# An image tower with a state space scan and experts: the order of all steps from a list scheduler, and the experts' linear bounds taken from PSUM

**Profile.** The page is one execution under the profiler, slowest core; times in us unless marked ns, Lnnn a source line. Parts: engine busy times, 40 slices in busy tenths (PEclk is TensorE's granted clock), DMA queues, the critical chain, the costliest instruction groups (busy, mean ns, idle before and its releaser), DMA issues.

```text
span 687.9 us, 10375 instructions
## 1 busy us (share of the span) xinstructions
PE 588.6 (86%) x3341; PEld 491.9 (72%) x3341; DVE 487.1 (71%) x937; ACT 276.9 (40%) x684; POOL 377.7 (55%) x437
## 2 busy tenths in 40 slices
PE   4866886978799988879999898999995989987996
PEld 3745775747688877658887776888873878866774
DVE  1146873899758689865967888897787875555664
ACT  1238563564434353433344444543331423222332
POOL 3323874946445456544754774675573664452664
PEclk8777597998899999999999997999997899997998
DMA  9960208550044233203432240453432453452872
GB/s 247 293 229 24 93 1 280 200 207 1 16 135 155 87 118 123 76 25 102 138 131 97 91 154 12 123 170 107 141 126 81 122 176 106 141 190 54 265 238 63
DMA packets 41826, 88.34 MB, mean 128 GB/s; under 512 B 9580, under 2 KB 34476, under 8 KB 35500
## 3 DMA queue, kind: packets, MB, share of 16 engines
q1 hardware_dynamic: 41772, 87.68, 39.5%
HBM read 77.24 MB, written 10.40 MB: 127 GB/s over the span
## 4 chain that ended last, share of the span: by engine, by line
PE 43%; DVE 25%; issue 10%; ACT 8%; DMA 6%; POOL 6%; SPq 2%; POOLq 0%; DVEq 0%; ACTq 0%
PE post L666 12%; PE pre L666 8%; DVE state L1161 7%; PE y_sum L666 7%; PE sums L666 6%; PE gate_up L666 5%; PE linear_up L666 5%; DMA w<-w_store 3%; DVE scratch L1281 3%; DVE fills L1152 3%; DVE scratch L1274 2%; ACT scratch L926 2%; ACT a_bar L926 2%; POOL scratch L1394 2%; PE fills L666 2%
## 5 line engine op out<-in xcount | busy, mean ns | idle before, releaser
L1375 POOL TENSOR_TENSOR read<-state,c_all 128x504 f32<-128x504 f32 (+1 forms) x120 | 143.3, 1197 | 115.1 <-DVE state L1161 78.1
L1394 POOL TENSOR_TENSOR scratch<-scratch 128x252 f32<-128x252 f32 (+1 forms) x120 | 83.7, 697 | 126.3 <-DVE scratch L1281 116.3
L1161 DVE TENSOR_TENSOR_SCAN state<-a_bar,fills 128x504 f32<-128x504 f32 (+1 forms) x120 | 132.9, 1107 | 6.4 <-ACT a_bar L926 1.5
L666 PE MATMUL y_sum<-read,ident 128*128 128x252 f32 (+1 forms) x480 | 133.2, 407 | 1.8 <-POOL read L1375 1.2
L926 ACT ACTIVATE scratch<-scratch 128x252 f32<-128x252 f32 (+1 forms) x120 | 47.4, 395 | 187.2 <-DVE scratch L1274 187.2
L666 PE MATMUL sums<-hid,w 128*128 128x252 f32 (+1 forms) x480 | 104.6, 379 | 8.3 <-POOL hid L1403 8.3
L926 ACT ACTIVATE a_bar<-dts,decay 128x245 f32<-128x245 f32 (+1 forms) x240 | 101.0, 470 | 13.2 <-DVE state L1161 13.2
L666 PEld LDWEIGHTS y_sum<-read,ident 128*128 128x128 f32 x480 | 93.4, 218 | 15.8 <-issue 4.8
L666 PE MATMUL gate_up<-t_high,w 128*128 128x252 f32 (+1 forms) x360 | 89.2, 318 | 15.7 <-DVE scratch L1274 10.2
L666 PE MATMUL linear_up<-t_high,w 128*128 128x252 f32 (+1 forms) x360 | 87.0, 312 | 9.1 <-ACT scratch L926 5.5
L1288 DVE SCALAR_TENSOR_TENSOR scratch<-scratch 128x252 f32<-128x252 f32 (+1 forms) x120 | 70.7, 589 | 33.7 <-ACT scratch L926 23.7
(11 more groups left out here) (167 smaller groups left out, 874.5 us busy)
## 6 DMA issues: line engine op xcount, KB each, us to landing
w<-w_store SPq DMA_DIRECT2D x40, 1152.0 KB, 5.5
route_rows<-mix_rows SPq DMA_DIRECT2D x192, 63.0 KB, 2.8
w_store<-w SPq DMA_DIRECT2D x8, 1152.0 KB, 5.1
scratch<-expert_w SPq DMA_DIRECT2D x16, 384.0 KB, 5.9
w<-expert_w SPq DMA_DIRECT2D x1, 2304.0 KB
route_rows<-mix_rows SPq DMA_DIRECT2D x48, 36.0 KB, 2.7
w_embed<-embed_w SPq DMA_DIRECT2D x3, 256.0 KB, 4.2
x_patch<-patches SPq DMA_DIRECT2D x1, 756.0 KB, 4.7
```

What stands on the lines that cost most here:

```text
L666: return nc.tensor.matmul(out, lhsT, rhs, start=start, stop=stop, skip_group_check=shared)
L1161: dve.tensor_tensor_scan(pair(state, i, c), pair(a_bar, i, c), pair(fills, i, c), 0.0, ALU.mult, ALU.add).then_inc(scanned.sem, 1)
L1375: pool.tensor_tensor(by_state(pair(read, i, c)), by_state(pair(state, i, c)), c_all[:, n:n + 2, 0:tok(c)], ALU.mult).then_inc(read_out.sem, 1)
L1394: pool.tensor_tensor(glu[:, 0:tok(c)], g_act[:, 0:tok(c)], l_clip[un % 2][:, 0:tok(c)], ALU.mult)\
```

**Starting point.**

- median of 3 runs: 692.45 us (690.57 to 695.71)
- the profiled execution: time, span: 689.67 us, 687.9 us
- TensorE matmul busy: 588.6 us, 86%
- VectorE busy: 487.1 us, 71%
- GpSimd busy: 377.7 us, 55%
- ScalarE busy: 276.9 us, 40%
- mean granted TensorE clock: 0.915
- chain that ended last: TensorE 43%, VectorE 25%, issue 10%, ScalarE 8%, DMA 6%, GpSimd 6%

**Task.**

```python
h = patches @ W + b                                  # 32 images x 36 tokens, 768 -> 192
x = layernorm(h)
z = rmsnorm(x) @ W_in.T;  z = z * sigmoid(rmsnorm(x) @ W_gate.T)
dt_in, Bm, Cm = split(z @ W_xproj.T);  dt = softplus(dt_in @ W_dt.T + b_dt)
s = scan(exp(dt * A), dt * z * Bm)                   # 384 channels x 16 states, along the 36 tokens
x = x + (sum_s(s * Cm) + D_skip * z) @ W_out.T
h = h + x + (silu(hf @ W_gate_ffn.T) * (hf @ W_up.T)) @ W_down.T     # hf = rmsnorm(x)
# experts, on x = layernorm(h), t = rmsnorm(x): 16 experts, top 4, all computed densely
g, l = split(t @ w1[e] + b1[e])
g = minimum(g, 7);  l = clip(l, -7, 7)
y[e] = (g * sigmoid(1.702 * g) * (l + 1)) @ w2[e] + b2[e]
h = h + x + sum_e(y[e] * softmax_of_top4[e])
```

**Modification.**

`schedule()` becomes a list scheduler. Each stream (first parts, scan, last parts, experts, splits of the weights) has its turns in a fixed order, and each turn has a place, counted in scan steps. Rough durations per step (`COST`), a hop of 0.12 us between engines and a model of when the engines come free give each candidate turn the time that TensorE and VectorE would idle for it; the turn with the lowest place plus 1.4 times that idle time is taken next. The embedding is handed out in six turns in place of three. In the experts VectorE reads the linear part from PSUM itself (bias and upper bound, `x_low`); the lower bound is taken in the product with the bounded gate (`x_gated`), and ScalarE computes tanh + 1 with a second activation (`x_one`), which GpSimd multiplies in.

```diff
-EMBED_PARTS = KP // 2
+EMBED_PARTS = KP
+FIRST_LOADS = KP // 2
...
-        first, second = [("x_gate", un)], [("x_linear", un), ("x_min", un), ("x_tanh", un)]
+        first, second = [("x_gate", un)], [("x_linear", un), ("x_min", un), ("x_tanh", un), ("x_one", un)]
         if un:
-            first += [("x_copy", un - 1), ("x_act", un - 1), ("x_clip", un - 1), ("x_glu", un - 1)]
+            first += [("x_low", un - 1), ("x_gated", un - 1), ("x_glu", un - 1)]
             second += [("x_scale", un - 1)]
         unit_turns += [first, second]
     last = UNITS - 1
-    unit_turns += [[("x_copy", last), ("x_act", last), ("x_clip", last), ("x_glu", last)], [("x_scale", last)]]
+    unit_turns += [[("x_low", last), ("x_gated", last), ("x_glu", last)], [("x_scale", last)]]
     turns = [[("x_logits", 0)], [("x_topk", 0)], [("x_exp", 0)] + unit_turns[0],
-             [("x_route", 0), ("x_min", 0), ("x_tanh", 0)], [("x_turn", 0)], [("x_mix", 0)],
+             [("x_route", 0), ("x_min", 0), ("x_tanh", 0), ("x_one", 0)], [("x_turn", 0)], [("x_mix", 0)],
              [("x_linear", 0)], [("x_start", 0)]] + unit_turns[2:]
...
+def rests_on(c, step, i):
+
+    if step in ("x_gate", "x_linear", "x_min", "x_tanh", "x_one", "x_low", "x_gated", "x_glu", "x_scale", "x_down"):
+        return {"x_gate": [("x_min", i - 1)], "x_linear": [("x_low", i - 1)], "x_min": [("x_gate", i)],
+                "x_tanh": [("x_min", i)], "x_one": [("x_tanh", i)], "x_low": [("x_linear", i)],
+                "x_gated": [("x_low", i), ("x_min", i)], "x_glu": [("x_gated", i), ("x_one", i)],
+                "x_scale": [("x_glu", i)], "x_down": [("x_scale", 2 * (i // 3) + 1)]}[step]
+    if step in ("decay", "fill", "drive_b", "advance", "read", "collect"):
+        return {"decay": [("advance", i - A_SLOTS)], "fill": [("advance", i - FILL_SLOTS)], "drive_b": [("fill", i)],
+                "advance": [("drive_b", i), ("decay", i), ("read", i - STATE_SLOTS)],
+                "read": [("advance", i), ("collect", i - READ_SLOTS)], "collect": [("read", i)]}[step]
+    return None
+
+
...
+    out, given, ended = [], set(), {}
+    free = {e: 0.0 for e in "PVSG"}
+    streams, reading = [], [0.0]
+
+    def stream(turns, places):
+        streams.append(list(zip(turns, places)))
+
+    def spread_over(n, first, last):
+        return [first + (last - first) * k / max(1, n - 1) for k in range(n)]
+
+    def lay(turn, chain, keep):
+
+        at, waits, end, pool_from = dict(free), 0.0, {}, reading[0]
+        for c, step, i in turn:
+            size = TOKENS[c] / TM
+            ready = chain
+            found = rests_on(c, step, i)
+            if found is not None:
+                ready = max([end.get((c, *f), ended.get((c, *f), 0.0)) for f in found])
+            elif end:
+                ready = max(ready, max(end.values()))
+            for engine, us in COST[step]:
+                start = max(at[engine], ready + HOP)
+                if step in TWO_PORTS and pool_from <= start:
+                    start = max(start, at["G"])
+                if engine in "PV":
+                    waits += start - at[engine]
+                elif engine == "G":
+                    pool_from = start
+                at[engine] = ready = start + us * (0.25 + 0.75 * size)
+            end[(c, step, i)] = ready
+        if keep:
+            free.update(at)
+            reading[0] = pool_from
+            ended.update(end)
+        return waits, max(end.values())
+
+    prep = []
     for c in range(NC):
-        if c and c + 1 < NC:
-            before += of_cut(c + 1, before_scan())
-        if c + 1 < NC:
-            spread += of_cut(c + 1, c_turns())
-        rate_before = 1.0 if not c else BEFORE_RATE
-        rate_after = AFTER_RATE if c + 1 < NC else 1.0
-        for i in range(SCAN_STEPS):
-            if i + 1 < SCAN_STEPS:
-                out += [(c, "decay", i + 1), (c, "fill", i + 1)]
-            elif c + 1 < NC:
-                out += [(c + 1, "decay", 0), (c + 1, "fill", 0)]
-            out.append((c, "drive_b", i))
-            j, r = divmod(i - 2, STEPS_PER_BLOCK)
-            if i > 2 and r == 0:
-                out.append((c, "y", j - 1))
-            if i == 2 and c:
-                out.append((c - 1, "y", NJ - 1))
-                after += of_cut(c - 1, after_scan())
-            for half in range(2):
-                if half:
-                    out += [(c, "advance", i), (c, "read", i)]
-                if experts:
-                    for _ in range(due("experts", EXPERT_RATE)):
-                        take(experts)
-                if after:
-                    for _ in range(due("after", rate_after)):
-                        follow()
-
-                if spread and (spread[0][0][0] == c or not before and i > 2 * STEPS_PER_BLOCK + spread[0][0][2]):
-                    take(spread)
-                if before:
-                    for _ in range(due("before", rate_before)):
-                        take(before)
-                if splits and half and i % SPLIT_STEPS[min(c, 1)] == 0:
-                    out.append(splits.pop(0))
-            if i >= 2:
-                out.append((c, "collect", i - 2))
-            elif c:
-                out.append((c - 1, "collect", SCAN_STEPS - 2 + i))
-    last = NC - 1
-    out += [(last, "collect", SCAN_STEPS - 2), (last, "collect", SCAN_STEPS - 1), (last, "y", NJ - 1)]
-    after += of_cut(last, after_scan())
-    while after or experts:
-        follow()
-        take(experts)
-    assert not before and not splits and not spread
+        b, s = of_cut(c, before_scan()), of_cut(c, c_turns())
+        if c == 0:
+            places = spread_over(len(b), -24.0, -1.0) + spread_over(len(s), -1.0, 5.0)
+        elif c == 1:
+            places = spread_over(len(b), -16.0, 20.0) + spread_over(len(s), 17.0, 24.0)
+        else:
+            p = SCAN_STEPS * (c - 1)
+            places = spread_over(len(b), p, p + BEFORE_SPAN) + spread_over(len(s), p + 17.0, p + 24.0)
+        if c == 1:
+            stream(b + s, places)
+        else:
+            prep += list(zip(b + s, places))
+    streams.append(prep)
+    scans = []
+    for c in range(NC):
+        turns = scan_turns(c)
+        if c:
+            ends = of_cut(c - 1, scan_end(c - 1))
+            turns = of_cut(c, turns)
+            first = turns.index([(c, "collect", 0)])
+            turns = turns[:first - 2] + ends + turns[first - 2:]
+        else:
+            turns = of_cut(0, turns)
+        scans += list(zip(turns, spread_over(len(turns), SCAN_STEPS * c, SCAN_STEPS * (c + 1) - 0.4)))
+    scans += [(turn, SCAN_STEPS * NC) for turn in of_cut(NC - 1, scan_end(NC - 1))]
+    streams.append(scans)
+    posts, routed = [], []
+    for c in range(NC):
+        a, x = of_cut(c, after_scan()), of_cut(c, expert_turns())
+        p = SCAN_STEPS * (c + 1) + 2.0
+        q = p + (AFTER_SPAN if c + 2 < NC else LAST_AFTER_SPAN)
+        posts += list(zip(a, spread_over(len(a), p, q)))
+        routed += list(zip(x, spread_over(len(x), q + 0.5, q + (EXPERT_SPAN if c + 2 < NC else LAST_EXPERT_SPAN))))
+    streams += [posts, routed]
+    stream([[(0, "split_w1", n)] for n in range(2 * PAIRS)], [-12.0, -8.0, -5.0, -2.0] + spread_over(12, *SPLIT_SPAN))
+    chain = [0.0] * len(streams)
+
+    while any(streams):
+        best = None
+        for n, turns in enumerate(streams):
+            if not turns:
+                continue
+            turn, place = turns[0]
+            inside = {s for s in turn}
+            if any(f not in given and f not in inside for step in turn for f in needed(*step)):
+                continue
+            waits, end = lay(turn, chain[n], False)
+            score = place + WAIT_WEIGHT * waits
+            if best is None or score < best[0]:
+                best = (score, n)
+        assert best, [t[0] for t in streams if t]
+        n = best[1]
+        turn, _ = streams[n].pop(0)
+        _, end = lay(turn, chain[n], True)
+        chain[n] = end
+        out += turn
+        given.update(turn)
     return out
...
-HEAD_SPLITS = (10, 13, 16, 18)
-HEAD_PAIRS = 3
-SECOND_LAG = 11
-SPLIT_STEPS = (6, 1)
-BEFORE_RATE = 1.0
-AFTER_RATE = 0.7
-EXPERT_RATE = 1.4
+
+COST = {
+    "embed": (("P", .85),), "embedded": (("S", .9),), "mean": (("P", .85),), "center": (("V", .68),),
...
+    "c_copy": (("S", .57),), "decay": (("S", .95),), "fill": (("P", .25),), "drive_b": (("V", .67),),
+    "advance": (("V", 1.2),), "read": (("G", 1.25),), "collect": (("P", .85),), "y": (("V", .48),),
...
+    "x_start": (("P", .85),), "x_gate": (("P", .57),), "x_linear": (("P", .57),), "x_min": (("V", .45),),
+    "x_tanh": (("S", .36),), "x_one": (("S", .36),), "x_low": (("V", .45),), "x_gated": (("V", .55),),
+    "x_glu": (("G", .7),), "x_scale": (("G", .7),), "x_down": (("P", .43),), "x_finish": (("V", 1.2),),
+    "split_w1": (("S", 1.), ("G", 2.)),
+}
+
```

(170 more changed lines are left out.)

32 lines of the change are left out of this document (removed).

**Outcome.** New time over old: 0.961, so faster.

| | before | after |
|---|---|---|
| median | 693.91 us (690.57 to 695.71) | 666.25 us (665.58 to 667.72) |
| ratio after / before, 95% interval | | 0.961 (0.956 to 0.966) |
| profiled span | 687.9 us | 663.8 us |
| TensorE busy, idle | 588.6, 99.3 us | 575.0, 88.8 us |
| VectorE busy, idle | 487.1, 200.8 us | 489.8, 174.0 us |

The account below looks back on a forecast made before the run. TensorE was taken as nearest to bounding the kernel, with VectorE holding the order in which it is fed. From 692.5 us: less 16 (experts) and 4 (placing), plus 3.3 (tail) and 3 (misplaced turns), gives 678.8, or 679 us; range 660 to 698.

Parts of the forecast that it names:

- the order's term: Scheduler's finer placing saves 4 of the 10 us TensorE idles from 50 to 100 us; misplaced turns cost 3 us.
- that the gain could only be idle time or clock: Whole kernel: the change removes no matmul, so only TensorE's idle time, about 99 us, or its clock can give a gain.
- The experts' term: Experts: VectorE no longer waits for ScalarE's copy; half of 31.8 us of TensorE waits, 16 us, saved, against 3.3 us lost.
- The loss of 3.3 us in the last stretch: Tail: an operation reading SBUF in 280 ns reads PSUM instead, like the gate's 474 ns; 0.19 us times 17 units.
- The embedding's term of zero: Embedding: handing it out in six turns moves nothing of size, counted as zero.
- The way to the slower side: Scan: rough durations put its steps behind expert or projection turns; one more microsecond for each of the last 24, giving 704 us.
- 12 us that the above leaves: Whole kernel: the net gain of the other terms, set against the slower scan steps in reaching 704 us.

**Why the prediction was right in direction and half the size.**

The prediction was 679 us, 13.5 us less, from two sources: VectorE freed from waiting for ScalarE in the experts (16 us saved, 3.3 us lost in the last stretch), and a finer order (4 us saved, 3 us lost to misplaced turns). The kernel went from 693.9 to 666.25 us.

**Main cause.** Two parts that add up. The new order alone gave 17.1 us (694.1 to 677.0 us), the new expert operations alone 11.5 us (694.1 to 682.6 us), both together 27.7 us. The order's part comes from the scheduler's look at how long a turn would leave the engines idle: with its weight at zero, and all else new, the kernel took 683.7 us, 17.4 us more. And it comes from counting VectorE's idle time: with only TensorE's counted it took 686.5 us, and TensorE's wait for the scan to free the fill banks was 31.5 us against 21.2. Whether VectorE's idle time alone would be enough was not tried.

**The step that failed: the order's term.** It was put at 4 us less 3 us, net 1 us, and measured 17.1 us. It was sized by TensorE's idle time from 50 to 100 us, where nothing was gained: TensorE was busy for 40.0 of those 50 us before and for 35.8 after. The gain comes later, where scan, projections and experts of several cuts share the in-order queues: the routing weights of the five cuts started 3.0, 5.5, 9.2, 15.2 and 24.9 us sooner than before. The 17.1 us hold the embedding in six turns too, which was part of that kernel.

A hint was there to be read: VectorE was idle for 200.8 of 687.9 us and yet had 25% of the chain that ended last. Its share fell to 14% (19% with the order alone, 21% with the operations alone). It is a hint and no measure: with the weight at zero the share was 12%, of a chain that could be followed over 69% of the span only, at 683.7 us.

**A second step that the rows don't bear out: that the gain could only be idle time or clock, as no matmul goes.** Of the 24.1 us between the profiled spans only 10.5 us are TensorE's idle time. Its busy time fell by 13.6 us, from 588.6 to 575.0 us, at a mean granted clock of 0.915 and 0.913. The matmuls into the fill banks show 358 ns each in place of 384. The profile models where matmuls end, so the split is rough, and what shortened them stays open; that less of the work met the lower clock is possible too.

**The experts' term had the right size by luck.** Net 12.7 us were forecast, 11.5 us measured with these operations alone. VectorE's 69 us of waits for ScalarE (in front of the clip and of the product) went to nothing, but 45 us of more waiting for TensorE's matmuls took their place, and VectorE's idle time fell from 200.8 to 183.2 us only. The saving was booked as half of three TensorE waits, 31.8 us together: for the scan, the gate bank and the linear bank. With the operations alone these were 19.8, 6.4 and 6.1 us, 32.3 together, so no part of it was saved there. With the order alone they were 18.2, 1.2 and 3.1 us, 22.5 together: it was the order that shortened them.

TensorE's idle time didn't fall with the operations alone (99.3 and 101.3 us); its busy time did, from 588.6 to 578.9 us. In that trace the clock accounts for most of it. From 50 to 100 us both kernels have 199 matmuls, busy for 40.0 us at a granted clock of 0.76 before and for 36.9 us at 0.86 here:

```profile
50.00:100.00 50.00, 36.90 (x199) 31.38 (x200) 38.46 (x65) 35.45 (x91) 31.94 (x36) 0.86 0.13 40
```

Over the whole span the mean granted clocks of 0.931 here and 0.915 before mean 94 and 117 us at the lower of the two levels, 1.2 GHz in place of 2.4. With TensorE busy for about 80% of those 23 us, as from 50 to 100 us before, that makes some 9 us of busy time, an estimate. But the clock isn't the gain: four runs of this kernel had clocks from 0.905 to 0.931 and took 681.6 to 685.6 us, seven of the kernel before 0.910 to 0.922 and 691.4 to 696.5 us. What the traces do show is where the gain arises. The first cut's result came no sooner (285.0 and 285.1 us), and the lead grew only after the experts had begun, to 7.7 us at the last cut's routing weights (618.4 against 626.1 us). That VectorE's waits stood in the way of the scan fits this, but the path by which it reached TensorE stays open.

**The loss of 3.3 us in the last stretch did not come.** The linear part's operation was to lose 0.19 us in each of 17 units. From the last cut's routing weights to its result 58.1 us passed before (626.1 to 684.2 us) and with the new operations alone (618.4 to 676.5 us). The linear operation did get dearer by reading PSUM, 480 ns against 280. The product got cheaper by more: 421 ns against 843. Of the last 43 us, before and after (L1382 bounds the gate, L1389 is the linear operation, L1397 the product):

```profile
L1288 DVE SCALAR_TENSOR_TENSOR scratch<-scratch 128x252 f32<-128x252 f32 x17 | 14.3, 843 | 9.0 <-POOL scratch L1394 4.5 <-ACT scratch L926 4.5
```

```profile
L1382 DVE TENSOR_SCALAR scratch<-gate_up,vec 128x252 f32<-128x252 f32 x17 | 8.2, 480 | 7.2 <-PE gate_up L772 6.6
L1389 DVE TENSOR_SCALAR scratch<-linear_up,vec 128x252 f32<-128x252 f32 x17 | 8.2, 480 | 5.2 <-PE linear_up L772 4.2
L1397 DVE SCALAR_TENSOR_TENSOR scratch<-scratch 128x252 f32<-128x252 f32 x18 | 7.6, 421 | 0.6
```

VectorE is 0.22 us a unit quicker there (1.60 to 1.38 us), and the stretch is no shorter (58.9 us in the new kernel): VectorE now waits for TensorE, 6.6 and 4.2 us. A price read from rows must be laid on the engine that sets the pace; here VectorE didn't.

**The embedding's term of zero was off.** In three turns in place of six, with all else new, the kernel took 673.75 us, 7.5 us more. The loss goes with a single wait of 8.88 us of TensorE, and that goes back to a DMA: ScalarE stood 8.14 us in front of expert weights whose load had been issued only after the patches' load, which itself waited 23.4 us for the embedding's matmuls (in the new kernel such a load goes out at 86.39 us, ahead of the patches). The scan's decay factors stood behind it on ScalarE, the scan step behind them on VectorE. So the turns of the embedding changed the order of two loads, which the scheduler doesn't model. Whether six turns are worth as much with the experts' old operations was not tried.

**The way to the slower side** was that rough durations would put the scan behind other turns, which would give 704 us (its "12 us that the above leaves" are 13.7 us by its own sum, which gives 703). The opposite came: the last scan step started at 526.9 us in place of 560.9, and the stretch behind it to the last result grew from 123.3 to 133.2 us. The scan had passed other work: the fourth cut's result came 57.4 us behind the last scan step before (618.3 us) and 65.9 us after (592.8 us).

**What to carry to other kernels.**

Where in-order engines share several streams of work, an engine with much idle time and yet a large share of the critical chain is a reason to try another order. A list scheduler with rough durations found a better one here, once it counted the idle time of the engine that feeds the busiest one: leaving VectorE out cost 20.3 us of 666, and fixed spreading without the look cost 17.4 us. Judge a new order by a milestone that everything must pass, as the last cut's routing weights here; the last scan step moved 11 us with no gain in one kernel. When one long wait stands out, follow it back over all queues, those that issue DMAs too: one of 8.88 us on TensorE went back to a load that the scheduler didn't model.

**What the runs showed of the hardware.**

The expert product on VectorE, with two inputs in SBUF, took longer when GpSimd had just begun an operation beside it. GpSimd's and VectorE's timelines of the kernel before (start, duration):

```profile
660.30 0.72 POOL L1403 TENSOR_TENSOR hid<-scratch,route_rows 128x252 f32<-128x252 f32 x1
```

```profile
660.33 0.97 DVE L1288 SCALAR_TENSOR_TENSOR scratch<-scratch 128x252 f32<-128x252 f32 x1 [0.49 <-ACT scratch L926]
```

and of the kernel after:

```profile
636.16 0.72 POOL L1512 TENSOR_TENSOR hid<-scratch,route_rows 128x252 f32<-128x252 f32 x1
```

```profile
636.87 0.42 DVE L1397 SCALAR_TENSOR_TENSOR scratch<-scratch 128x252 f32<-128x252 f32 x1
```

Before, the product started 0.03 us after GpSimd's multiplication by the routing weights and ended 0.28 us after that did; after, it started as GpSimd ended, and took 0.42 us. Both products read two SBUF inputs. The Trainium skill's page "SBUF — State Buffer", section "SBUF: two separate sides", says that the port pair which the two engines share goes to the one that starts first for its whole instruction, and that the other one blocks; a VectorE operation with two SBUF inputs is concerned when GpSimd's reads SBUF. These two pairs of rows agree in that the later one is held up; that it is blocked to the end they don't show, as the 0.28 us left after GpSimd's end are less than the 0.42 us that the product takes free. The overlap at the end of the kernel went with the new operations, in which the product no longer waits for the tanh: with them in the old order it took 421 ns there too. That the scheduler models the overlap made no difference, 665.1 us without the rule and 666.3 us with it.
